# One pool of eight PSUM banks, with routing and shared expert as separate lines of a static schedule

### What does this kernel compute?

```python
h = tok(x)                                # cumlogsumexp recurrence, 3 products of 128x128
h = h + attn(layernorm(h))                # q, k, v, gate, retention, wo, norm, fc1, gelu, norm, fc2, norm
h = h + moe(layernorm(h))
# moe, for token t with normalised state x_t:
#   p = softmax(x @ router_w.T + bias); top 6 of 64, renormalised gates; capacity 3024 tokens per expert
#   shared  = (silu(x @ Wg_s) * (x @ Wu_s)) @ Wd_s / 2, two shared experts
#   routed  = sum over the 6 experts of gate * (silu(x @ Wg_e) * (x @ Wu_e)) @ Wd_e
#   out_t   = shared + routed
```

### What was edited?

The eight PSUM banks go into one pool (one is kept for setup until the first FFN). Each product takes a bank (some take two) when the schedule reaches it and gives it back when it is read; TensorE waits for the reader of the bank's last user. Stage b2 is split in three: b2 (the two norms and the transposed tokens), rt (routing) and sh (shared expert), each with semaphores of its own; the shared expert's scratch moves from b2_sq to by. Waits between steps that only guarded a shared bank go, and fc2 is placed ahead of spread1. Segments are 5, 5, 5, 5, 5, 4, 3 groups (still 304 units), and the order among equals, AHEAD, changes.

```diff
-SEGS = (6, 6, 6, 6, 4, 2, 2)
+SEGS = (5, 5, 5, 5, 5, 4, 3)
...
-MB = 2
+BANKS = 8
...
+TAKES = {("a1", "zf"): 1, ("a1", "zi"): 1, ("a1", "zh"): 1, ("a2", "center"): 1, ("a2", "var"): 1, ("a2", "kv"): 2, ("a2", "q"): 1,
...
-        ("center", "PE", .95, "a1.h r-1"), ("sq", "ACT", .95, "center"), ("hb", "ACT", .61, "a1.h b2.h1-2"),
+        ("center", "PE", .95, "a1.h"), ("sq", "ACT", .95, "center r-1"), ("hb", "ACT", .61, "a1.h b2.h1-2"),
...
-        ("sq0", "ACT", .51, "a2.r rsb-1"), ("var0", "PE", .95, "sq0 r2-1"), ("rs0", "ACT", 1.15, "var0"),
+        ("sq0", "ACT", .51, "a2.r"), ("var0", "PE", .95, "sq0"), ("rs0", "ACT", 1.15, "var0"),
         ("x1", "DVE", .66, "rs0"), ("fc1_0", "PE", .95, "x1"), ("hp0", "ACT", .59, "fc1_0"),
-        ("fc1_1", "PE", .95, "hp0"), ("hp1", "ACT", .59, "fc1_1"), ("fc1_2", "PE", .95, "hp1"), ("hp2", "ACT", .59, "fc1_2"),
-        ("fc1_3", "PE", .95, "hp2"), ("hp3", "ACT", .59, "fc1_3"), ("gelu", "ACT", 4.5, "hp3"), ("hs0", "DVE", .6, "gelu"),
-        ("hs1", "DVE", .7, "hs0"), ("hs2", "DVE", .7, "hs1"), ("fsq01", "ACT", .94, "gelu"), ("s01", "DVE", .6, "fsq01"), ("fsq23", "ACT", .94, "s01"),
+        ("fc1_1", "PE", .95, "x1"), ("hp1", "ACT", .59, "fc1_1"), ("fc1_2", "PE", .95, "x1"), ("hp2", "ACT", .59, "fc1_2"),
+        ("fc1_3", "PE", .95, "x1"), ("hp3", "ACT", .59, "fc1_3"), ("gelu", "ACT", 4.5, "hp3"), ("hs0", "DVE", .6, "gelu"),
+        ("hs1", "DVE", .7, "hs0"), ("hs2", "DVE", .7, "hs1"), ("fsq01", "ACT", .94, "gelu r2-1"), ("s01", "DVE", .6, "fsq01"), ("fsq23", "ACT", .94, "s01"),
         ("s23", "DVE", .65, "fsq23"), ("ssum", "DVE", .7, "s23"), ("var1", "PE", 1.9, "ssum hs2"), ("msq", "ACT", .25, "var1"),
-        ("vs", "DVE", .33, "msq"), ("rs1", "ACT", .43, "vs"), ("spread1", "PE", .35, "rs1"), ("rsb", "ACT", .48, "spread1"),
-        ("fc2", "PE", 3.7, "rsb"), ("r2", "DVE", 1.36, "fc2 b2.center2-1")],
+        ("vs", "DVE", .33, "msq"), ("rs1", "ACT", .43, "vs"), ("fc2", "PE", 3.7, "gelu"), ("spread1", "PE", .35, "rs1"), ("rsb", "ACT", .48, "spread1"),
+        ("r2", "DVE", 1.36, "fc2 rsb b2.center2-1")],
     "b2": [
-        ("center2", "PE", .95, "b1.r2 h1s-1"), ("sq2", "ACT", .95, "center2"), ("var2", "PE", .95, "sq2"),
-        ("rs2", "ACT", 1.15, "var2"), ("h1", "DVE", 1.36, "rs2 a2.hb store-1"),
+        ("center2", "PE", .95, "b1.r2"), ("sq2", "ACT", .95, "center2 rt.router-1 sh.sh_u-1"), ("var2", "PE", .95, "sq2"),
+        ("rs2", "ACT", 1.15, "var2"), ("h1", "DVE", 1.36, "rs2 a2.hb sh.store-1"),
         ("center3", "PE", .95, "h1"), ("sq3", "ACT", .95, "center3"), ("var3", "PE", .95, "sq3"), ("rs3", "ACT", 1.15, "var3"),
-        ("xf", "DVE", .6, "rs3"), ("xt", "PE", .5, "xf"), ("xtok", "ACT", .48, "xt"),
-        ("router", "PE", .95, "xtok"), ("top", "DVE", 1.1, "router"), ("match", "DVE", 1.15, "top"),
+        ("xf", "DVE", .6, "rs3"), ("xt", "PE", .5, "xf"), ("xtok", "ACT", .48, "xt")],
+    "rt": [
+        ("router", "PE", .95, "b2.xf"), ("top", "DVE", 1.1, "router"), ("match", "DVE", 1.15, "top"),
         ("mask", "DVE", 1.25, "match"), ("rank", "PE", .5, "mask"), ("exp", "ACT", .34, "mask"), ("pos", "DVE", .2, "mask"),
-        ("gates", "DVE", 1.35, "exp pos"),
-        ("pages", "DVE", 2.95, "rank"), ("keys", "DVE", 3, "pages gates"), ("rows", "DVE", 2.35, "keys"), ("pick", "DVE", 1.3, "rows"),
-        ("sh_g", "PE", .95, "keys"),
-        ("she", "ACT", .63, "sh_g"), ("shm", "DVE", .34, "she"), ("shs", "ACT", 1.25, "shm"), ("shg", "DVE", .6, "shs"),
-        ("sh_u", "PE", .95, "shg"), ("sh_h", "DVE", .6, "sh_u"), ("sh_d", "PE", .95, "sh_h"), ("h1s", "DVE", .6, "sh_d"),
-        ("store", "SP", .1, "h1s")],
+        ("gates", "DVE", 1.35, "exp pos"), ("pages", "DVE", 2.95, "rank"), ("keys", "DVE", 3.0, "pages gates"),
+        ("rows", "DVE", 2.35, "keys"), ("pick", "DVE", 1.3, "rows")],
+    "sh": [
+        ("sh_g", "PE", .95, "b2.xf"), ("she", "ACT", .63, "sh_g"), ("shm", "DVE", .34, "she"), ("shs", "ACT", 1.25, "shm"),
+        ("shg", "DVE", .6, "shs"), ("sh_u", "PE", .95, "b2.xf"), ("sh_h", "DVE", .6, "sh_u shg"), ("sh_d", "PE", .95, "sh_h"),
+        ("h1s", "DVE", .6, "sh_d"), ("store", "SP", .1, "h1s")],
...
-AHEAD = ("seg", "comb", "unit", "b2", "b1", "a2", "a1")
+AHEAD = ('b2', 'b1', 'unit', 'seg', 'a2', 'comb', 'sh', 'a1', 'rt')
...
-                "xT": [("unit", "T", k), ("unit", "G", k - 1)], "G": [("unit", "xT", k), ("unit", "h", k - 2), ("seg", "row", s)],
-                "ge": [("unit", "G", k)], "gm": [("unit", "ge", k)], "L": [("unit", "gm", k)],
+                "xT": [("unit", "T", k), ("unit", "G", k - 1)], "G": [("unit", "xT", k), ("seg", "row", s)],
+                "ge": [("unit", "G", k), ("unit", "h", k - 2)], "gm": [("unit", "ge", k)], "L": [("unit", "gm", k)],
...
-        free_banks = [(0.0, i, None) for i in range(MB)]
+        free_banks = [(0.0, i, None) for i in range(BANKS - 1)]
+        taken = {}
...
-                    if key[:2] in takes:
-                        if not free_banks:
-                            continue
-                        at = max(at, free_banks[0][0])
+                    n = TAKES.get(key[:2], 0)
+                    if n > len(free_banks):
+                        continue
+                    if n:
+                        at = max(at, free_banks[n - 1][0])
...
-            if key[:2] in takes:
-                _, self.bank[key], self.bank_before[key] = free_banks.pop(0)
-            if key[:2] in gives:
-                user = (key[0], gives[key[:2]], key[2])
-                free_banks = sorted(free_banks + [(done, self.bank[user], user)], key=lambda b: b[:2])
+            if key[:2] in TAKES:
+                mine, free_banks = free_banks[:TAKES[key[:2]]], free_banks[TAKES[key[:2]]:]
+                self.bank[key], self.bank_before[key] = [i for _, i, _ in mine], [user for _, _, user in mine]
+                taken[key] = [(i, (key[0], key[1], n, key[2])) for n, (_, i, _) in enumerate(mine)]
+            for step in GIVES.get(key[:2], ()):
+                mine = taken[(key[0], step, key[2])]
+                at_end = len(mine) - 1 if key[:2] == ("a2", "den") and len(mine) == 2 else 0
+                i, user = mine.pop(at_end)
+                free_banks = sorted(free_banks + [(done, i, user)], key=lambda b: b[:2])
...
-        FA, FB, FX = [bank("FA0"), bank("FA1")], bank("FB"), bank("FX")
-        GU, MX = [bank("GU0"), bank("GU1")], [bank("MX0"), bank("MX1")]
+        PS = [bank(f"PS{i}") for i in range(BANKS)]
+        SET = PS[BANKS - 1]
...
+            seen = {}
+
+            def need(signal, value):
+
+                if seen.get(signal.name, 0) < value:
+                    pe.wait_ge(signal, value)
+                    seen[signal.name] = value
...
+            def own_bank(line, step, i, n=0):
+
+                user = plan.bank_before[(line, step, i)][n]
+                if user is not None:
+                    need(*freed[user[:3]](user[3]))
+                return passing(line, step, i, n)
 
...
+            def stage_rt(step, b):
                 if step == "router":
-                    pe.wait_ge(b2_act, did(B2_ACT, "xtok", b))
...
+            def stage_sh(step, b):
                 if step == "sh_g":
-                    pe.wait_ge(b2_dve, did(B2_DVE, "nrun", b))
-                    mm(FX[:, 0:N], wsh[:, 0, :], bc[:, :], start=True, stop=True).then_inc(b2_pe, 1)
+                    need(b2_dve, did(B2_DVE, "xf", b))
+                    mm(own_bank("sh", step, b)[:, 0:N], wsh[:, 0, :], bc[:, :], start=True, stop=True).then_inc(sh_pe, 1)
                 if step == "sh_u":
-                    pe.wait_ge(b2_dve, did(B2_DVE, "shg", b))
-                    mm(FX[:, 0:N], wsh[:, 1, :], bc[:, :], start=True, stop=True).then_inc(b2_pe, 1)
+                    need(b2_dve, did(B2_DVE, "xf", b))
+                    mm(own_bank("sh", step, b)[:, 0:N], wsh[:, 1, :], bc[:, :], start=True, stop=True).then_inc(sh_pe, 1)
                 if step == "sh_d":
-                    pe.wait_ge(b2_dve, did(B2_DVE, "sh_h", b))
-                    mm(FX[:, 0:N], wsh[:, 2, :], by[:, :], start=True, stop=True).then_inc(b2_pe, 1)
...
+                    if b >= 1:
+                        act.wait_ge(rt_pe, did(RT_PE, "router", b - 1))
+                        act.wait_ge(sh_pe, did(SH_PE, "sh_u", b - 1))
+                    go(bc[:, :], passing("b2", "center2", b)[:, 0:N], ACT.Copy).then_inc(b2_act, 1)
...
```

More of the change, by code:

```diff
@@ L46 @@
 OB = 2
-MB = 2
+BANKS = 8
+TAKES = {("a1", "zf"): 1, ("a1", "zi"): 1, ("a1", "zh"): 1, ("a2", "center"): 1, ("a2", "var"): 1, ("a2", "kv"): 2, ("a2", "q"): 1,
[4 rows of a table added]
+         ("unit", "T"): 1, ("unit", "G"): 1, ("unit", "H"): 1, ("unit", "Y"): 1, ("seg", "tabm"): 1, ("comb", "turn"): 1}
+GIVES = {("a1", "z0"): ["zf"], ("a1", "z1"): ["zi"], ("a1", "z2"): ["zh"], ("a2", "sq"): ["center"], ("a2", "rs"): ["var"],
[6 rows of a table added]
```

(96 more changed lines are left out.)

407 lines of the change are left out of this document (202 added, 205 removed), and 10 rows, old and new, of tables (GIVES, TAKES).

### Where does the old version spend its time?

The page is one execution under the profiler, slowest core; times in us unless marked ns, Lnnn a source line. Parts: engine busy times, 40 slices in busy tenths (PEclk is TensorE's granted clock), DMA queues, the critical chain, the costliest instruction groups (busy, mean ns, idle before and its releaser), DMA issues.

```text
span 2977.5 us, 41536 instructions
## 1 busy us (share of the span) xinstructions
PE 2280.2 (77%) x11863; PEld 1622.2 (54%) x11863; DVE 1975.1 (66%) x5578; ACT 1937.2 (65%) x3457; POOL 1704.1 (57%) x1541
## 2 busy tenths in 40 slices
PE   2775676899976798997689997588999888888810
PEld 1443343676743466664366674356676666676610
DVE  2567766656666788767677777877777777644432
ACT  2556545788754688886578787568878777665500
POOL 0033444333246777535777756777763677676677
PEclk9777767899976899998789998789989999998855
DMA  8322222443311244431134442124433344454411
GB/s 224 143 92 95 74 97 86 137 119 111 114 55 52 81 128 134 130 97 51 52 114 129 131 125 59 40 77 121 119 116 105 92 117 118 133 155 140 129 42 31
DMA packets 425802, 310.09 MB, mean 104 GB/s; under 512 B 55178, under 2 KB 404090, under 8 KB 421108
## 3 DMA queue, kind: packets, MB, share of 16 engines
q1 hardware_dynamic: 342868, 193.71, 21.9%
q0 software_dynamic: 73728, 65.37, 8.5%
q10 hardware_dynamic: 8992, 48.36, 4.6%
HBM read 154.46 MB, written 186.65 MB: 115 GB/s over the span
## 4 chain that ended last, share of the span: by engine, by line
PE 49%; DVE 20%; ACT 19%; issue 7%; POOL 3%; ACTq 1%; DMA 0%; POOLq 0%; DVEq 0%
PE MX L762 9%; PE GU L748 8%; PE MX L755 3%; POOL yg L1035 3%; PE FB L678 3%; PE MX L732 3%; PE FB L569 2%; ACT hT L980 2%; PE FA L638 2%; PE FB L667 2%; ACT s_t L973 2%; PE MX L600 1%; PE FA L617 1%; PE FX L562 1%; ACT yo L986 1%
## 5 line engine op out<-in xcount | busy, mean ns | idle before, releaser
L1018 POOL DMA_INDIRECT xs<-xtok,rows x768 | 831.4, 1082 | 908.5 <-DVE mf L1333 419.3
L1035 POOL DMA_INDIRECT yg<-ys,rows x768 | 870.5, 1134 | 356.7 <-issue 298.3
L762 PE MATMUL MX<-wdn,hT 64*128 x2432 | 374.4, 298 | 65.7 <-ACT hT L980 63.6
L762 PEld LDWEIGHTS MX<-wdn,hT 64*128 64x128 f32 x2432 | 317.5, 201 | 164.7 <-issue 157.7
L748 PE MATMUL GU<-wgu,xT 128*128 x2432 | 383.5, 307 | 27.8 <-ACT xT L965 24.4
L748 PEld LDWEIGHTS GU<-wgu,xT 128*128 128x128 f32 x2432 | 333.7, 212 | 93.7 <-issue 84.1
L1380 DVE TENSOR_TENSOR p_t<-GU,s_t 128x256 f32<-128x256 f32 x304 | 128.0, 421 | 199.2 <-ACT s_t L975 198.1
L986 ACT ACTIVATE yo<-MX 128x512 f32<-128x512 f32 x304 | 179.7, 591 | 116.6 <-PE MX L762 113.5
L755 PE MATMUL MX<-eye,p_t 128*64 128x128 f32 x1216 | 202.4, 294 | 58.8 <-DVE p_t L1382 49.8
L980 ACT ACTIVATE hT<-MX 64x512 f32<-64x512 f32 x304 | 177.5, 584 | 86.5 <-PE MX L755 83.1
L755 PEld LDWEIGHTS MX<-eye,p_t 128*64 128x64 f32 x1216 | 137.8, 121 | 144.7 <-DVE p_t L1382 93.2
(11 more groups left out here) (259 smaller groups left out, 4734.6 us busy)
## 6 DMA issues: line engine op xcount, KB each, us to landing
xa<-xs SPq DMA_DIRECT2D x304, 256.0 KB
ys<-yo SPq DMA_DIRECT2D x304, 256.0 KB
xs<-yg ACTq DMA_DIRECT2D x33, 1152.0 KB, 4.4
xs<-xtok,rows POOLq DMA_INDIRECT x768
yg<-ys,rows POOLq DMA_INDIRECT x768
hs<-h SPq DMA_DIRECT2D x32, 252.0 KB
hr<-hs SPq DMA_DIRECT2D x32, 252.0 KB, 2.9
out<-hr SPq DMA_DIRECT2D x32, 252.0 KB
```

What stands on the lines that cost most here:

```text
L762: last = mm(M[:, t], hT[:, t], wdn[:, bass.ds(e, 128)], start=True, stop=True)
L1018: pool.indirect_dma_start(xs[s % COPIES][0:ROWS[s], :], bass.IndirectOffsetOnAxis(ap=rows[:, b % HELD, i:i + 1].bitcast(u32), axis=0), xto ...
L1035: pool.indirect_dma_start(yg[0:T, n % YB, j * D:(j + 1) * D], None, ys[s % COPIES][0:ROWS[s], :], bass.IndirectOffsetOnAxis(ap=rows[:, b % ...
```

### How fast was the old version?

| | |
|---|---|
| median of three runs | 2973.09 us (2970.64 to 2976.65) |
| profiled execution | 2979.67 us, span 2977.5 us, granted TensorE clock 0.847 in the mean |
| busy, share of the span | TensorE 2280.2 us (77%), DVE 1975.1 (66%), ACT 1937.2 (65%), POOL 1704.1 (57%) |
| TensorE busy by stretch | 0 to 75 us: 17.93; 75 to 600: 366.6; 600 to 2600: 1695.8; 2600 to 2850: 195.7; 2850 to 2977: 4.4 |
| first and last expert matmul (G) | 541.7 us and 2830.5 us |
| scatters, first and last | 181.9 us and 2617.5 us, 768 of them |
| gathers, first and last | 857.7 us and 2968.7 us, 768 of them |
| TensorE idle in front of a matmul, whole span | 133.6 us for the weighed sums of the gathers; 100.9 us for DVE's last routing step (in front of the shared expert); 63.6, 49.8 and 24.4 us for hT, p_t and xT of a unit |
| POOL idle in front of a scatter | 419.3 us for DVE's step mf (the last steps of routing) |
| start of the attention's outer product in the fill | 184.65, 248.02, 306.69, 365.61, 430.39, 495.40 us |

### What was predicted before the run?

No engine was taken to bound the whole kernel; TensorE was busiest, 77% of the span, idle in four stretches with different limits. 2973 - 30 - 30 - 30 - 30 - 20 = 2833, put at 2840 us, range 2745 to 2945.

### What happened to the run time?

New time over old: 0.9206, so faster.

The changed kernel takes 2737.42 us (median of four, 2728.96 to 2745.75) against 2973.02 us (2970.64 to 2976.65): a ratio of 0.9206, 95% interval 0.9171 to 0.9242, or 235.6 us less. The forecast was 2840 us with a range down to 2745; the direction held, the size did not.

What follows compares the result with a forecast made beforehand.

Steps and rivals of the forecast that it cites:

- The fill: Up to the first expert matmul: 50 to 55 us a group, not about 62; earlier units give 30 us, shorter groups about 30.
- The middle: 600 to 2600 us, TensorE idle about 304 us: removing waits for routing and shared expert gives 30 us; unit's own waits mostly stay.
- The clock: Outside the full stretches, already granted 0.93, fewer gaps on TensorE should raise the granted clock, about 30 us in all.
- The end: After the last unit: only the last segment's 72 gathers remain, its 34 units covering the previous 96; about 20 us back.
- The way to the other side: Late routing and gathers land segments late, units starve, POOL pushes a longer gather queue behind the last scatter: 3010 us; slower 0.10.

### Why was the prediction right in direction and too small?

**The main cause.** The change pays because two of its parts act together: the new structure (eight banks in one pool, routing and shared expert split from b2, and the waits between them freed) and the new order in which ties among the lines are decided. With the segments 5, 5, 5, 5, 5, 4, 3 in all four kernels:

| | units ahead of stages (old order) | stages ahead of units (new order) |
|---|---|---|
| private banks, one b2 line | 3006.87 us | 3080.55 us |
| pool of banks, split lines | 3005.26 us | 2737.42 us |

The new structure alone moves nothing clear of the spread of the runs (-1.6 us), the new order alone costs 73.7 us, and both save 269.4 us. The two new orders are alike only as far as the lines allow: without the split, routing and shared expert go first with b2, and with it they go near the end. The traces say how. With units first, the units of a segment run as a burst: with only the old order put back into the changed kernel (3005.3 us), 46 run in 260 us, while three groups pass, and then almost none for 129 us at 0.76 of the clock. With stages first but two waits put back (the shared expert behind the end of routing, the next group's centring behind the shared expert: 3009.7 us), a group takes 84 us, the segment lands late and the units still run out. Only with both do stages pass at 75 us a group while units run at ten a group, near the 9.2 that are needed. So the long stretches without units (gaps of over 30 us between the starts of two expert matmuls) go from 493 us to 68, and the time from the first unit to the last scatter from 2075.8 to 1927.8 us.

**The fill, given 60 us plus part of the clock's 30: the marks came out, the reason did not.** I forecast 50 to 55 us a group and the first unit near 440 us; it was 51 us ((438.8 - 182.5) / 5 between starts of fc2, the FFN's second product) and 452.8 us, 88.9 earlier. I put the old pace of 62 us down to the chain behind one bank. With the new order kept, the two waits could be put back (51 us a group) or the banks made private again (52) and the pace stayed. With all the structure kept and only the old order put back it was 60 us ((420.3 - 181.5) / 4), and with the new order in the structure of before also 60 ((441.5 - 201.2) / 4). So here too it takes order and structure together; the order had no part in my reasoning, and that the pace came out as forecast was in part luck. Which part of the structure the fill needs is open. Nor is an earlier start a gain by itself: with only the segments changed, in the kernel before, the first unit came 67 us earlier and the kernel took 34 us more.

**The middle, given 30 us: the step that failed.** I read 600 to 2600 us as one stretch with 304 us of scattered idle time, looked for waits to remove, and found few. From the first unit to the last scatter it gave 148.0 us instead (2075.8 to 1927.8). It was two regimes in turn. In the kernel before, three stretches without units (847 to 1025, 1353 to 1503 and 1820 to 1984 us, 492 us in all) hold 330.6 us of TensorE work at a clock of 0.70 to 0.79; at 0.93 and 91% busy, as with units, I estimate the same work at about 294 us ((116.55 x 0.70 + 107.02 x 0.77 + 107.07 x 0.79) / 0.93 / 0.91), so some 200 us lay in them. The change in the order of the lines was in the diff and I gave it no term; undone alone, it takes back 268 us. The unit's own waits, which I expected mostly to stay, rose from 137.8 to 195.5 us over the span, and the kernel was faster all the same.

**The clock, given 30 us for fewer gaps: right in kind.** TensorE's busy time fell by 79 us for the same matmuls, a mean granted clock of 0.872 against 0.847. It is not a saving beside the others: the low clock went with the stretches without units. The page "TensorE: Matmul & The Clock Gate" of the Trainium skill, section "What's actually happening", says that the chip sets the clock by how busy the engine has recently been; the windows agree, 0.70 to 0.79 at 65 to 71% busy against 0.91 to 0.97 at 87 to 93%. One part of the change cost clock, and I had not seen it: fc2, placed ahead of spread1 (the product that spreads the factor of the inner norm), kept TensorE busy for 164.4 us against 123.5 for the same 256 matmuls. In the trace 100 of them ran wholly at the lower of the clock's two levels, 1.2 GHz, and 18 before; with private banks and fc2 behind spread1 again it was 12, and 121.6 us.

**The end, given 20 us: it gave nothing.** I took the 72 gathers of the last segment as all that would follow the last unit, since its 34 units would cover the 96 of the segment before. 99 did, against 90 before, and the time from the start of the last expert matmul to the end went from 147.0 to 159.8 us (from the last scatter, 360.0 to 363.3). With everything ahead of it faster, GpSimd's queue of gathers was longer: 246 after the last scatter instead of 228, at about 1.38 us each, which is 339 of the 363 us. 78 of them belonged to a third segment that I had not counted. With the old segments (6, 6, 6, 6, 4, 2, 2) put back into the changed kernel, 71 units instead of 48 remained at the last scatter, 480 us followed it, and the kernel took 99 us more; the new segments alone, in the kernel before, cost 34 us.

**The way to the other side.** I feared that routing and gathers, late in the order, would land segments late and starve the units, at 3010 us. With the two waits put back this is what the trace shows: the units run out four times (361 us), the stretch from the first unit to the last scatter takes 2157.5 us instead of 1927.8, and 408.3 us follow the last scatter instead of 363.3, at 3009.7 us in all. Whether the late gathers or the late scatters starve them more was not tried. That the total meets my 3010 is chance, as I had worked it out for no such run. The freed waits are what keeps it from happening; the step of the change that I took for the main saving in the fill was in fact the condition for the new order.

**What stays open.** How the split and the freed waits divide their share, and which places in the new order matter, was not tried: that the stages stand ahead of the units, or that routing and shared expert stand behind b1 and a2. The fill, where no unit runs, shows that the order among the stages counts too (60 against 51 us a group). That private banks cost 104 us was measured with the freed waits and the new order only, and with fc2 behind spread1.

### What carries over to other kernels?

Look at one kind of work over time before averaging a long stretch: a producer and a consumer that take turns show as digits that fall to zero, and here 492 us of such turns held some 200 us by my estimate. In a static schedule the priority that decides ties sets the rate of each line, and it must fit the rate at which the other delivers (9.2 units a group here); test it together with the dependences, since the order alone cost 74 us, the structure alone gave nothing, and the two gave 269. And once the front is faster, look again at the queue at the end: GpSimd's gathers, one each 1.38 us, did not give back anything.

### What did the runs show of the hardware?

The granted clock fell to 0.70 to 0.79 in stretches in which TensorE was still busy 65 to 71% of the time. In the longest of them in the kernel before, 847 to 1025 us, the longest single wait is 5.9 us (11.2 and 14.4 us in the other two):

```profile
PE FB L565 <- ACT sqa L898: 7.3, 2, 5.9
PE MX L769 <- DVE ejc L1363: 5.8, 1, 5.8
```

So a schedule that only thins TensorE's work, without stopping it for long, pays at the clock as well. In the trace of the kernel before, the same G matmul takes 275 ns in the median wholly at the upper level of the clock (2.4 GHz, 2058 of them) and 421 ns wholly at the lower (1.2 GHz, 360 of them).

Where a product stands in the schedule can decide which level of the clock it meets. Moved ahead of spread1, fc2 had 100 of its 256 matmuls wholly at 1.2 GHz instead of 18 and kept TensorE busy 41 us longer. Its matmul takes 586 ns in the median at the upper level and 1047 at the lower.
